# A graph layer on one core: the second norm folded into W1 and the bias, and 34 instead of 23 feed-forward tiles woven into the gathers

**Profile.** How to read it: one execution, slowest core, us unless ns; L and a number is a source line. 1 busy time by engine, 2 the same in 40 slices (tenths; PEclk the granted TensorE clock), 3 DMA queues, 4 the chain that set the end, 5 groups by cost and what they waited for, 6 DMA issues and landing times. The chain is left out here.

```text
span 3238.8 us, 44093 instructions
## 1 busy us (share of the span) xinstructions
PE 2816.5 (87%) x11444; PEld 1838.5 (57%) x11445; DVE 2230.5 (69%) x3559; ACT 684.1 (21%) x1191; POOL 2136.5 (66%) x2484
## 2 busy tenths in 40 slices
PE   5869999979968857988999999999998697799898
PEld 2438888836557746763433343333434496688787
DVE  9955555566576626767777777777777698666566
ACT  1003333301111102321001101010101363233333
POOL 0047777678888877757777777777777440566565
PEclk7979999989989978999999999999999656899999
DMA  3414444456556644437777777777777883577564
GB/s 105 127 55 149 153 154 152 138 192 224 203 185 215 237 148 167 133 106 229 226 225 232 232 229 224 231 232 229 229 225 211 212 301 111 187 263 245 165 207 150
DMA packets 283694, 618.40 MB, mean 191 GB/s; under 512 B 57670, under 2 KB 62799, under 8 KB 283624
## 3 DMA queue, kind: packets, MB, share of 16 engines
q0 software_dynamic: 120416, 316.67, 33.0%
q1 hardware_dynamic: 135656, 249.51, 22.9%
q10 hardware_dynamic: 27552, 51.39, 4.4%
HBM read 461.65 MB, written 161.39 MB: 192 GB/s over the span
## 5 line engine op out<-in xcount | busy, mean ns | idle before, releaser
L212 POOL DMA_INDIRECT rec_d<-rec,to x782 | 876.9, 1121 | 229.3 <-issue 223.9
L1602 POOL DMA_INDIRECT gathered<-y_d,table x834 | 806.6, 967 | 261.0 <-issue 149.1
L1615 PE MATMUL PA<-gathered,onehot 128*128 128x512 f32 x1668 | 829.8, 619 | 84.4 <-DMA gathered<-y_d,table 56.5
L1712 DVE TENSOR_TENSOR agg<-agg,PA 128x512 f32 x834 | 570.9, 685 | 255.1 <-PE PA L1615 188.2
L1615 PEld LDWEIGHTS PA<-gathered,onehot 128*128 128x128 f32 x1668 | 280.2, 190 | 544.3 <-DVE agg L1712 293.3
L2461 DVE TENSOR_TENSOR ZLm<-PTZm,ZHm 128x512 fp32r<-128x512 f32 x112 | 77.5, 692 | 144.9 <-ACT ZHm L2435 144.9
L206 POOL COPY to<-place_i 128x17 int32 (+3 forms) x72 | 20.7, 287 | 195.2 <-DVE place_i L607 170.8
L2350 POOL DMA_INDIRECT ZX<-zx_d,from_m x112 | 122.5, 1094 | 29.5 <-issue 21.3
L2390 PE MATMUL PHm<-e_hi,ZHm 128*128 x448 | 136.6, 305 | 3.1 <-DVE ZLm L2461 2.8
L1697 DVE TENSOR_TENSOR onehot<-PC,row_f 128x768 f32<-128x768 f32 x139 | 132.2, 951 | 0.0
L2390 PE MATMUL PHm<-e_hi,ZLm 128*128 x448 | 126.4, 282 | 0.0
(11 more groups left out here) (450 smaller groups left out, 6653.7 us busy)
## 6 DMA issues: line engine op xcount, KB each, us to landing
Qc<-q_d SPq DMA_DIRECT2D x14, 1792.0 KB, 16.4
Kc<-k_d SPq DMA_DIRECT2D x14, 1792.0 KB, 10.8
gathered<-y_d,table POOLq DMA_INDIRECT x834, 3.8
xn_d<-XN SPq DMA_DIRECT2D x49, 256.0 KB
q_d<-Q SPq DMA_DIRECT2D x49, 256.0 KB, 2.0
k_d<-K SPq DMA_DIRECT2D x49, 256.0 KB
v_d<-V SPq DMA_DIRECT2D x49, 256.0 KB, 2.1
XNc<-xn_d ACTq DMA_DIRECT2D x49, 256.0 KB, 5.7
```

Of the source, the lines that this page charges most:

```text
L212: e.indirect_dma_start(dest, bass.IndirectOffsetOnAxis(to[s][0:rows, j:j + 1], 0), rec[s][0:rows, 2 * j:2 * j + 2], None).then_inc(scat.se ...
L1602: e.indirect_dma_start(gathered[t % 2][j][:, :], None, y_d, bass.IndirectOffsetOnAxis(table[:, GRP * t + j, 0:1], 0))\
L1615: e.matmul(PA[j][:, :], onehot[s][:, j, :], gathered[s][j][:, :], start=True, stop=True)\
L1712: e.tensor_tensor(rows, rows, PA[j][:, :], ALU.add).then_inc(f_add.sem, 1)
```

**Starting point.**

| | us |
|---|---|
| median of 3 runs | 3239.3 (3233.38 to 3242.53) |
| the profiled execution, its own time | 3240.59 |
| its span in the trace | 3238.8 |
| front block, from its scatters to the first gather | 1194 to 1463 |
| first to last gather issued | 1463.2 to 2522.9 |
| front block, 1260 to 1400 (140 us): PE / DVE / POOL busy | 127.6 / 109.7 / 103.0 |
| gather block, 1500 to 2500 (1000 us): PE / DVE / POOL busy | 914.0 / 771.2 / 760.2 |
| granted TensorE clock there (share of full) | 0.98 and 1.00 |
| GpSimd idle between its scatters in the first block and those of the second | 20.57 |

**Computes.**

```python
agg = jax.ops.segment_sum(x[col], row, num_segments=x.shape[0])      # graph branch
...
sa = _flow_attention(_layernorm(x, g1, be1), Wq, bq, Wk, bk, Wv, bv, Wo, bo)[0]
x = x + sa
h = _layernorm(x, g2, be2)
h = jax.nn.gelu(h @ W1 + b1, approximate=False) @ W2 + b2            # 512 -> 256 -> 512
return x + h
```

**Patch.** The second norm's rows are no longer normalised before W1. W1 scaled by g2 is centred once by its column means (`w1_mid`), which takes the row mean out of the product; the raw rows Y are transposed, and 1/deviation is applied to the product in the same VectorE instruction that adds the bias. The pass that wrote U goes. In the front block the root moves from GpSimd (add, power) to ScalarE (Sqrt) and VectorE (reciprocal), its stages are closer together, the output has four buffers instead of two, and 28 of the 49 loads of `agg` are issued one tile at a time in the loop. 34 tiles instead of 23 are woven into the gathers, four turns a tile instead of six, and the front block has 15 instead of 26. The scatters of the front block go from 34 turns of 4 to 17 turns of 7; one turn of 17 moves to the first block.

```diff
-        SCAT_A, SCAT_B, SCAT_C = 1, 18, 19
-        SCAT_E, SCAT_LAST = 4, 34
-        FUSED = 23
+        SCAT_A, SCAT_B, SCAT_C = 2, 18, 19
+        SCAT_E, SCAT_LAST = 7, 17
+        FUSED = 34
         FRONT = TILES - FUSED
-        STEPS = 6
+        STEPS = 4
...
+        XMS = 4
+        XM = [*Es.two("XMe", [P, D]), qsum, ksum]
...
+        AGG_FIRST, AGG_SIZE, AGG_LOADS = 3, 7, 2
...
# front block, gpsimd
-                def root(t, s):
-                    e.wait_ge(f_mv.sem, f_mv.after(t))
...
-                    e.tensor_tensor(sc[:, :], mv[s][:, 1:2], eps_c, ALU.add).then_inc(f_rs.sem, 1)
-                    e.wait_ge(f_rs.sem, f_rs.after(t, 1))
-                    e.tensor_tensor(rs[s][:, :], sc[:, :], mhalf, ALU.pow).then_inc(f_rs.sem, 1)
...
-                stages(e, SCAT_LAST, (0, scatter), (-EARLY_TURNS, root_of_front))
+                stages(e, SCAT_LAST, (0, scatter))
# front block, tensor
+                for c in range(C):
+                    mm = e.matmul(column_sums, ones[:, :], w1_mid[:, c, :], start=(c == 0), stop=(c == C - 1))
+                mm.then_inc(s_mean4, 1)
...
-                        mm = e.transpose(PTU[:, c, :], U[:, c * P:(c + 1) * P], ident[:, :])
+                        mm = e.transpose(PTU[:, c, :], Y[s][:, c * P:(c + 1) * P], ident[:, :])
...
-                stages(e, FRONT, (1, turn_u), (3, attention), (1, first_products), (4, turn_q),
+                stages(e, FRONT, (1, turn_y), (2, attention), (1, first_products), (3, turn_q),
                        (0, second_products), (1, turn_hidden))
# front block, scalar
+                    e.activation(sc[s][:, :], mv[s][:, 1:2], ACT.Sqrt, bias=eps_c).then_inc(f_dev.sem, 1)
...
+                            e.dma_start(agg[:, bass.ds(u * D, D)], tile_rows(self_d, u)).then_inc(s_agg, 16)
# front block, vector
+                for c in range(C):
+                    e.tensor_scalar(w1_mid[:, c, :], raw1[:, c, :], g2col[:, c:c + 1], None, ALU.mult)\
+                        .then_inc(s_scaled, 1)
+                e.wait_ge(s_mean4, 1)
+                for c in range(C):
+                    e.scalar_tensor_tensor(out=w1_mid[:, c, :], in0=column_sums, scalar=-1.0 / D,
+                                           in1=w1_mid[:, c, :], op0=ALU.mult, op1=ALU.add).then_inc(s_mid4, 1)
...
-                    e.tensor_tensor(HB[:, :], PH[:, 0:HID], b1_rows[:, :], ALU.add).then_inc(f_hb.sem, 1)
-
-                def normal(t, s):
-                    e.wait_ge(f_rs.sem, f_rs.after(t))
-                    e.wait_ge(f_tu.sem, f_tu.after(t - 1))
-                    e.tensor_scalar(U[:, :], Y[s][:, :], mv[s][:, 0:1], rs[s][:, :], ALU.subtract, ALU.mult)\
-                        .then_inc(f_u.sem, 1)
+                    e.scalar_tensor_tensor(out=HB[:, :], in0=PH[:, 0:HID], scalar=rs[s][:, :], in1=b1_rows[:, :],
+                                           op0=ALU.mult, op1=ALU.add).then_inc(f_hb.sem, 1)
+
+                def root(t, s):
+                    e.wait_ge(f_dev.sem, f_dev.after(t))
+                    e.reciprocal(rs[s][:, :], sc[s][:, :]).then_inc(f_rs.sem, 1)
...
# gather block, tensor: spread() runs steps[j] behind its spread j
-                    spread(m * STEPS, 0, lambda: turn_q(m))
-                    attention(m)
-                    spread(m * STEPS + 1, 1)
-                    spread(m * STEPS + 2, 0)
-                    turn_u(m)
-                    spread(m * STEPS + 3, 1)
-                    first_products(m)
-                    spread(m * STEPS + 4, 0)
-                    turn_hidden(m)
-                    spread(m * STEPS + 5, 1)
-                    second_products(m)
+                    spread(m * STEPS, 0, {2: lambda: turn_q(m)})
+                    spread(m * STEPS + 1, 1, {0: lambda: attention(m), 3: lambda: turn_y(m)})
+                    spread(m * STEPS + 2, 0, {1: lambda: first_products(m), 5: lambda: turn_hidden(m)})
+                    spread(m * STEPS + 3, 1, {3: lambda: second_products(m)})
# gather block, vector: turn() runs steps[j] behind its add j
-                    turn(m * STEPS + 1, 1, lambda: y_of(m), lambda: y_statistics(m))
-                    turn(m * STEPS + 2, 0, lambda: sum_up(m), lambda: normal(m))
-                    turn(m * STEPS + 3, 1, lambda: low_u(m))
...
-                    turn(m * STEPS + 4, 0, lambda: bias(m), lambda: scaled_q(m + 1))
-                    turn(m * STEPS + 5, 1, lambda: low_hidden(m), lambda: xn_with_bias(m + 1))
-                    turn(m * STEPS + 6, 0, lambda: mixed(m), lambda: low_q(m + 1))
+                    turn(m * STEPS, 0, {4: lambda: low_q(m)})
+                    turn(m * STEPS + 1, 1, {1: lambda: y_of(m), 2: lambda: y_statistics(m), 4: lambda: sum_up(m),
+                                            5: lambda: low_u(m)})
...
+                        turn(m * STEPS + 2, 0, {2: lambda: bias(m), 4: lambda: scaled_q(m + 1)})
+                        turn(m * STEPS + 3, 1, {1: lambda: low_hidden(m), 3: lambda: xn_with_bias(m + 1),
+                                                5: lambda: mixed(m)})
```

More of the change, by code:

```diff
@@ L232, in gps_layer_kernel @@
         SCAT_TURNS = EJ // SCAT
-        SCAT_A, SCAT_B, SCAT_C = 1, 18, 19
-        SCAT_E, SCAT_LAST = 4, 34
-        FUSED = 23
+        SCAT_A, SCAT_B, SCAT_C = 2, 18, 19
+        SCAT_E, SCAT_LAST = 7, 17
+        FUSED = 34
         FRONT = TILES - FUSED
-        STEPS = 6
-        EARLY_TURNS = SCAT_LAST - FRONT
-        assert EARLY_TURNS > 0 and EARLY_TURNS % 2 == 0 and FUSED * STEPS < ETILES // GRP
+        STEPS = 4
+        assert FUSED * STEPS < ETILES // GRP
         assert SCAT_E * SCAT_LAST == SCAT * (SCAT_TURNS - SCAT_A - SCAT_B - SCAT_C)
@@ L1201, in gps_layer_kernel @@
         raw2 = Once.sb("w2_raw", [P, HC, D])
+        w1_mid = Once.sb("w1_mid", [P, C, HID])
         g2col = Once.sb("g2col", [P, C])
@@ L1214, in gps_layer_kernel @@
         UL = Es.two("UL", [P, C, P], F32R)
[L1215 to L1220, removed]
         HB = Es.sb("HB", [P, HID])
@@ L1224, in gps_layer_kernel @@
         HL = Es.sb("HL", [P, HC, P], F32R)
+        X = Es.two("Xe", [P, D])
+        XN = Es.two("XNe", [P, D])
+        Y = Es.two("Ye", [P, D])
+        XMS = 4
+        XM = [*Es.two("XMe", [P, D]), qsum, ksum]
+        QS = Es.two("QSe", [P, D])
         stats = Es.two("stats_e", [P, 6])
@@ L1227, in gps_layer_kernel @@
         rs = Es.two("rs_e", [P, 1])
-        sc = Es.sb("sc_e", [P, 1])
+        sc = Es.two("sc_e", [P, 1])
         PTQ = Es.ps("PTQ", [P, C, P])
@@ L1241, in gps_layer_kernel @@
         s_v4 = sem("s_v4")
+        s_scaled = sem("s_scaled")
+        s_mean4 = sem("s_mean4")
+        s_mid4 = sem("s_mid4")
+        column_sums = PHT[:, :, :].rearrange("p c n -> p (c n)")[:, 0:HID]
         f_slot = flow("f_slot_e", 2)
         scat = transfers("scat_e", SCAT_E, credit=0)
-        x_in, xn_in, qs_in, xm_out = transfers("x_in4"), transfers("xn_in4"), transfers("qs_in4"), transfers("xm_out")
+        x_in, xn_in, qs_in = transfers("x_in4"), transfers("xn_in4"), transfers("qs_in4")
+        xm_out = transfers("xm_out", period=XMS)
         f_qs = flow("f_qs")
@@ L1253, in gps_layer_kernel @@
         f_mv = flow("f_mv4")
-        f_rs = flow("f_rs4", 2)
-        f_u = flow("f_u")
+        f_rs = flow("f_rs4")
+        f_dev = flow("f_dev4")
         f_tu = flow("f_tu")
@@ L1267, in gps_layer_kernel, with by_two @@
         f_xm = flow("f_xm")
-        flows = [f_slot, scat, x_in, xn_in, qs_in, xm_out, f_qs, f_tq, f_qh, f_ql, f_po, f_xnb, f_y, f_st, f_mv, f_rs, f_u,
+        flows = [f_slot, scat, x_in, xn_in, qs_in, xm_out, f_qs, f_tq, f_qh, f_ql, f_po, f_xnb, f_y, f_st, f_mv, f_dev, f_rs,
                  f_tu, f_uh, f_ul, f_ph, f_hb, f_hg, f_th, f_hh, f_hl, f_pf, f_sum, f_xm]
-        AGG_LOADS = 7
-        assert TILES % AGG_LOADS == 0
+        AGG_FIRST, AGG_SIZE, AGG_LOADS = 3, 7, 2
+        AGG_REST = TILES - AGG_FIRST * AGG_SIZE
+        assert AGG_REST % AGG_LOADS == 0 and AGG_REST // AGG_LOADS < FRONT
+        def by_two(step):
+            return lambda t, s: step(t, s % 2)
         with nc.Block() as block:
@@ L1304, in store @@
                     e.dma_start(tile_rows(xm_d, t), XM[s][:, :]).then_inc(xm_out.sems[s], 16)
[L1306 to L1309, removed]
+                stages(e, FRONT, (5, by_two(load_qs)), (3, by_two(load_xn)), (3, by_two(load_x)), (0, store), period=XMS)
+                for t in range(FRONT - XMS, FRONT):
+                    e.wait_ge(xm_out.sems[t % XMS], xm_out.after(t, t % XMS))
+                e.wait_ge(s_agg, 16 * (AGG_FIRST + AGG_REST))
             @block.gpsimd
@@ L1342, in _, with turn_y @@
                 mm.then_inc(s_mm4, 1)
+                e.wait_ge(s_scaled, C)
+                for c in range(C):
+                    mm = e.matmul(column_sums, ones[:, :], w1_mid[:, c, :], start=(c == 0), stop=(c == C - 1))
+                mm.then_inc(s_mean4, 1)
                 e.wait_ge(s_v4, 4)
-                def turn_u(t, s):
```

(126 more changed lines are left out.)

5 lines of the change are left out of this document (removed).

**Estimate beforehand.** The prediction took tiles, with TensorE nearly always busy, to bound the front block and GpSimd's issue the gathers. Terms -90 + 5 + 4 + 17 = -64, a few more from the front chain, about -68: 3171 us, range 3138 to 3220.

**After the run.** Run time went down by 2.3%.

| | before | after |
|---|---|---|
| median of 4 runs, us | 3237.06 (3233.38 to 3242.53) | 3162.36 (3158.78 to 3163.29) |
| ratio, 95% interval | | 0.9766, 0.9747 to 0.9785 |
| span of the profiled execution, us | 3238.8 | 3157.0 |

The change made the kernel 74.7 us faster. The predicted time was 3171 us with a range from 3138 to 3220.

What follows compares the result with a forecast made beforehand.

Steps and rivals of the forecast that it cites:

- Eleven tiles at 8.2 us, 90 us off the front block: Front block: eleven of 26 tiles leave, each about 8.2 us with TensorE nearly always busy, so 90 us less.
- 125 of tiles and 55 of start and drain: Front block: the remaining 15 tiles need about 125 us, plus 55 us of start and drain.
- the scatters just below at 167: Front block: 119 scatters in 17 turns need about 167 us, staying just below the tiles' time.
- 5 us for the column means: Before the front loop: a new chain VectorE, TensorE, VectorE, ScalarE for W1's column means, estimated to add 5 us.
- 4 us for the early scatter turn: First block: one more scatter turn, 22 us, beside 20.6 us of idle GpSimd, adds about 4 us.
- The gathers, 17 us longer: Gather block: GpSimd's issue paces four turns at 30.5 us; 0.5 us allowed for each of 34 tiles, 17 us more.
- 28.8 of work: Gather block, TensorE per tile: 24 spreads at 21.2 us plus products and transposes at about 7.6, together 28.8 us.
- one wait of 0.69 us a tile: Gather block: TensorE's wait for a VectorE result, 0.69 us once a tile in the kernel before.
- A few us from the shorter front chain: Front block: no pass over normalised rows and no root on GpSimd, a few us less, taking -64 to about -68.
- The way to slower, four turns above 33 us through in-order waits: Gather block: TensorE and VectorE waits raise four turns from 30.5, 95 us more, about 3255 us; slower given 0.09.

**Why the prediction was right, and where its terms were off.**

The main cause of the 75 us is the move: eleven tiles left the front block, where a tile cost 7.3 to 8.05 us, for the gather block, where 34 tiles together cost 22 us. With the fold and the new front block alone, 26 tiles in front and 23 in the gathers, the kernel took 3207.1 us, ratio 0.992 to before; with the move as well 3162.4, ratio 0.9766. So about 27 us come from the fold with the new front block and 45 to 50 from the move. Without any woven tile the gathers took 1041.5 us (one run), with 34 woven tiles 1063.8: 0.66 us a tile.

The steps of the prediction:

- **Eleven tiles at 8.2 us, 90 us off the front block.** The size held, the account did not. The front block fell by 96.3 us, from 273.6 to 177.3. The prediction had the 15 tiles left end the block at 180 us, 125 of tiles and 55 of start and drain, with the scatters just below at 167. The scatters took 168 us (1204.0 to 1372.0), as forecast. But the 167 left out the 9.3 us from the last scatter to the first gather, and the 55 held the like for the tiles, 10.3 us before. Counted alike, the scatters end the block after 177 us; the tiles came every 7.3 us instead of 8.05, were done after 156, and would have ended it at about 167 (an estimate, 156 and 10.3). So GpSimd's scatters end the block. With the early scatter turn put back into it, 17 scatters more, the block took 22.2 us more, and its tiles were done 43 us ahead of the first gather.
- **5 us for the column means.** Nothing was to be seen: the first transposes of q began 36.1 us into the block before and 36.2 after.
- **4 us for the early scatter turn.** It cost 11.1 us. The prediction set 22 us of scatters against 20.6 us in which GpSimd stood still. The turn took 26.7 us (201.1 to 227.8), one issue alone 5.18, and another 4.48 us passed from the last issue to the next block, 4.48 to 4.49 in all four kernels traced with that turn: by this reading those 4.5 us had been part of the 20.6 and were never free.
- **The gathers, 17 us longer.** They became 4.1 us longer. The prediction kept GpSimd's issue as the pace, 30.5 us for four turns, and allowed 0.5 us a tile for TensorE's waits. That GpSimd would go on setting the pace was the weak step. In the kernel after, TensorE had no wait for a gather left (0.0 us in 960, against 45.3 before). Two issues of GpSimd a tile were held up by VectorE adds of two SBUF operands; with an operand from PSUM in these adds the issues were short, but the gathers stayed at 1061.2 us and GpSimd began to wait for TensorE, up to 1.0 us at a time. TensorE's step for four turns and a tile is 30.7 us in both kernels, 30.67 in the kernel after: 28.1 of work, by subtraction, and 2.6 of waits for VectorE's low parts (80.3 us in 31 tiles). The prediction had 28.8 of work and counted one wait of 0.69 us a tile; the trace of before had two, 24.3 us in 21 tiles. That work sized 0.7 us too high and waits sized 2 us too low end only 0.14 us above the 30.53 of before is luck.
- **A few us from the shorter front chain.** This term was mis-sized: it was 4 us in the sum, and the fold with the new front block alone, with 26 tiles still in front, measured 27; its trace has 26.1 us less in the front block and 6.0 in the gathers. In the changed kernel the scatters hide part of it.
- **The way to slower, four turns above 33 us through in-order waits.** They were 30.7; the waits came, at 2.6 us a tile, but there was room for most of them.

By stretches, the prediction had about -89 us for the front block, +4 for the first block and +17 for the gathers, -68 in all; the traces show -96, +11 and +4, -81, and the medians -75. Errors of both signs lie in that sum, and the total came out nearer than its terms. Nor is the fold what makes four turns a tile possible, as one may read the diff. With the rows of the woven tiles normalised again, at four turns a tile with the steps set anew, the kernel took 3159.6 us and the gathers 1066.7.

What stays open: whether the gathers would come down to 1041.5 us if TensorE's 2.6 us of waits a tile and the held-up issues went together (only the issues were tried), and which part of the new front block made its tile cheaper.

**What to carry to other kernels.**

Work that is moved beside a paced stream costs what the slowest engine then needs beyond the old pace, not its own length: measure the stream without the work (here 1041.5 us) to see what it costs. When a block is cut short, ask which other engine's work in it then ends last, and count for each the way to the next block; here the last scatter ended 12 us behind the last tile. Two engines that keep the same step need not both be at their limit: shorten one and see whether the pace moves. Idle time in front of a block's end contains the hand-over itself (4.5 us here), which the moved scatters did not fill.

**What the runs showed of the hardware.**

GpSimd's issue of a gather takes 0.95 us here, and longer if it begins while VectorE runs an add with both operands in SBUF: by 0.43 us when 0.55 us of the add were left (1603.34 in the kernel after), by 0.18 when 0.31 were left (1621.29). With the rows normalised in the gathers the same was seen beside the pass that scales q, with 0.64 us left:

```profile
1628.63 0.69 DVE L1731 TENSOR_TENSOR place_i<-place_i,scale_all 128x512 f32<-128x512 f32 x1
1628.68 1.44 POOL L1623 DMA_INDIRECT gathered<-y_d,table  x1 [0.30 <-issue]
```

So the issue waits for about the end of the add, and only an issue that begins inside one is hit. In the kernel after, 65 issues began inside such an add of a woven tile with over 0.15 us of it left, and each was longer by what was left less 0.12 to 0.13 us; 68 had begun 0.08 us or more ahead of such an add, and none of them took over 0.96. With one operand from PSUM, at the same 0.68 us, the issue stayed at 0.95. The Trainium skill, page "SBUF — State Buffer", section "Who interferes with whom", says that a VectorE instruction with two SBUF inputs contends with a GpSimd instruction that reads SBUF, and one with at most one SBUF input, outside the two-port modes, does not; this trace agrees. The same section infers that `tensor_tensor` does not stall the generation of descriptors; here the issue of an indirect gather was held up by it for up to 0.5 us, and the measurement decides.
